# Attention with routing on one core: order of DVE's step, lags of the routing stages, and the bank of the ranks

## The chip, the core and the metric

The kernel runs on one core of one Trainium2 chip. A core has TensorE (PE, with weight loads shown apart as PEld), VectorE (DVE), ScalarE (ACT), GpSimd (POOL) and SyncE (SP, which here only issues DMAs). Each engine works through its own list of instructions in order; they meet through semaphores. The metric is the device time of one execution in microseconds (us).

## The reference, cut to what matters

Two layers of a gated cross-attention block, in float32, on 32 x 64 = 2048 tokens of width 256. The part that the change touches is the first attention and the choice of experts behind it:

```python
# first attention: 32 heads' worth of channels in groups, softmax(5 * qn^T kn) v with unit-length q and k
qk = ALPHA * jnp.einsum('bhdq,bhdk->bhqk', qn, kn)
out = jnp.einsum('bhqk,bhdk->bhdq', jax.nn.softmax(qk, axis=-1), vh)
x = x + jnp.tanh(g_xattn[0]) * out
# routing: 32 experts, the best 6 for each token
scores = jax.nn.sigmoid(layernorm(x) @ gate_w)
topk_w, topk_i = jax.lax.top_k(scores, TOP_K)
topk_w = topk_w / (jnp.sum(topk_w, axis=-1, keepdims=True) + 1e-20)
```

The expert products, the shared expert, the second attention and the second feed-forward follow; the change leaves them as they are.

## The kernel before, in words

The tokens are 16 tiles of 128 rows (`NT` = 16). `head_attention` runs the first attention as a software pipeline of `STEPS` = 23 steps. In step k each engine does its part for several tiles at once, each with its own lag. The helper `staggered` writes the steps out: within a step the order of the stages in the list is the engine's order, and nothing is reordered later.

For a tile t the way is: DVE `norm` (step t), POOL `squares` (t), PE `sum_heads` and, for t < 8, `turn_context` (t), DVE `floor` (t + 1), ACT `invert` (t + 1, between its exponentials 3 and 4), POOL `high` and DVE `scale` (t + 2), DVE `low` and POOL `fill` (t + 3), a DMA of the tile out to `split_dram` and eight DMAs back in head order (SP's `store` and `load_heads`), PE `score` and ACT `exponential` in eight units w = 0 to 7 (t + 5), PE `weigh` of unit w three units later (`LATE`, so its last three fall into step t + 6), and DVE `finish` (t + 7), which reads the weighed sums from one of two PSUM banks (`mix`), divides and adds the result to X through `add_parts` (POOL for tiles 0 to 8, DVE from tile 9, `SUMMED`).

PE's `weigh` of unit 0 of a tile waits until the tile two before has left its `mix` bank (`out_ready`, set by `finish`): in step k it is the tile k - 5, and it needs `finish` of tile k - 7, of the same step.

The routing, `route_parts`, rides along in the same steps with tiles in pairs (chunks, `CT` = 2): DVE `stats` and ACT `rstd`, DVE `norm` (of the route, line 822), PE `turn`, ACT `keep_turned`, PE `score` (line 775), ACT `exponential` (line 801), then on DVE the choice of six experts (`sigmoid`, `largest`, `strike`, `weigh`), PE `rank` (how many earlier tokens went to the same expert), DVE `place_keys`, `largest_keys`, `match`, `list_weights`, and POOL `send`, six indirect DMAs a tile. What the 23 steps do not reach is done in the next block, `finish_dispatch`, where the expert weights are loaded, split in two parts by ACT and DVE, and the shared expert is computed.

DVE's order in a step before is: `norm`, route's `norm` and `place_keys`, `low`, `sigmoid` and `largest_keys`, `scale`, `largest` and `match`, `finish`, `strike` and `list_weights`, `floor`, `weigh`, `stats`. ACT runs `rstd` after its unit 6, the copies of turned rows after unit 7, the route's exponentials after unit 2. PE runs the ranks after unit 2. `turned`, `logits` and `ranks` of the route lie in PSUM bank 7; `sums` of the attention is bank 6.

Of the kernel before, what the change touches and what calls it, by code (L numbers as in the profile page):

```python
# [10 lines left out]
ACT = mybir.ActivationFunctionType  # L11
# [3 lines left out]
P = 128  # L15
BATCH, SEQ, D = 32, 64, 256
# [197 lines left out]
def head_attention(nc, c, i, ctx_of_route, split_dram, x_dram, ct_dram, spare_rows):  # L214
# [8 lines left out]
    with ExitStack() as ctx:  # L223
# [4 lines left out]
        SLOTS = 4  # L228
        route = route_parts(nc, ctx_of_route, c, i)
        x_ready = route.x_ready  # L230
# [19 lines left out]
        xn_ready, square_ready, sums_ready = sem("xn_ready"), sem("square_ready"), sem("sums_ready")  # L250
        floored_ready, inverse_ready, log_ready = sem("floored_ready"), sem("inverse_ready"), sem("log_ready")
        unit_ready, high_ready, split_ready = sem("unit_ready"), sem("high_ready"), sem("split_ready")
# [69 lines left out]
        @block.gpsimd  # L322
        def _(pool):
            def squares(t, r4):
                r = r4 % 2
                context_wait(pool, t)
                pool.wait_ge(xn_ready, t + 1)
                if past(t, 2):
                    pool.wait_ge(sums_ready, t - 1)
                nc.gpsimd.tensor_tensor(square[:, r, :, :], both[:, t, :, :], both[:, t, :, :], ALU.mult).then_inc(square_ready, 1)  # L330

            def high(t, r4):
                r = r4 % 2
                pool.wait_ge(inverse_ready, t + 1)
                if past(t, 2):
                    pool.wait_ge(stored, 16 * (t - 1))

                nc.gpsimd.tensor_tensor(split[:, r, :, 0, :], both[:, t, :, :], inverse[:, r, :, :], ALU.mult).then_inc(high_ready, 1)

            def fill(t, r4):  # L340
                if isinstance(t, int) and t <= 4:
                    pool.wait_ge(turned_out, t // 2 + 1 if t < 4 else NT // 2)
                if past(t, SLOTS):
                    pool.wait_ge(weighed, UNITS * (t - SLOTS + 1))
                for m in range(PER_QUAD):
                    last = nc.gpsimd.tensor_copy(vals[:, r4, :, m, :, 8 * m:8 * m + HEAD], c.CT5[:, t, :, :, m, :])
                last.then_inc(vals_ready, 16)

            staggered(flat([(2, high), (0, squares), (3, fill)]), 0, 7)
            route.prepare_gpsimd(pool)  # L350
            staggered(flat([(2, high), (0, squares), (3, fill)]) + [(AHEAD + 2, SUMMED, lambda t: add_parts(nc.gpsimd, pool, t))]
                      + route.gpsimd(pool), 7, STEPS)

        @block.tensor
        def _(pe):
# [53 lines left out]
            for w in range(UNITS):  # L409
                stages += flat([(AHEAD, score(w)), (AHEAD + (w < LATE), weigh((w - LATE) % UNITS))])  # L410
                if w == 0:
                    stages += scores_of_route
                if w == 2:
                    stages += ranks_of_route
                if w == 5:
                    stages += flat([(0, sum_heads), (0, turn_context)]) + turns_of_route
# [3 lines left out]
        def _(act):  # L420
# [27 lines left out]
            for w in range(UNITS):  # L448
                stages += flat([(AHEAD, exponential(w))])
                if w == 2:  # L450
                    stages += exps
                if w == 3:
                    stages += flat([(1, invert)])
                if w == 5:
                    stages += flat([(0, keep_turned)])
                if w == 6:
                    stages += rstds
                if w == 7:
                    stages += copies
            staggered(stages, 0, STEPS)  # L460

        @block.vector
        def _(dve):
# [30 lines left out]
            def finish(t, r4):  # L494
# [18 lines left out]
                if t >= SUMMED:  # L513
                    if t == SUMMED:
                        dve.wait_ge(x_ready, SUMMED)
                    add_parts(nc.vector, dve, t)

            r0, r1, r2, r3, r4, r5 = route.vector(dve)
            staggered(flat([(0, norm)]) + r0 + flat([(3, low)]) + r1 + flat([(2, scale)]) + r2 + flat([(AHEAD + 2, finish)]) + r4
                      + flat([(1, floor)]) + r5 + r3, 0, STEPS)  # L520

# [154 lines left out]

def route_parts(nc, ctx, c, i):

# [6 lines left out]
    PAD = 2  # L685
    STATS, NORM, CHOOSE, RANK, SEND = 8, 10, 14, 15, 16
    last = lambda ch: CT * ch + CT - 1
    r = Core()
    gw, xt = sb("gw", [P, KT, EXPERTS]), sb("xt", [P, 2, KT, P])
    r.xt = xt  # L690
    small = sb("small", [P, 4, CT, EXPERTS])
    exp_z, comb, key = small[:, 0:2, :, :], small[:, 2, :, :], small[:, 3, :, :]
    slots = sb("slots", [P, NT, TOP], I32)
# [27 lines left out]
    logits = c.ps[:, 7, D:D + CT * EXPERTS].rearrange("p (t e) -> p t e", e=EXPERTS)  # L721
    ranks = c.ps[:, 7, D + P:D + P + CT * EXPERTS].rearrange("p (t e) -> p t e", e=EXPERTS)
    tiles = lambda ch: slice(CT * ch, CT * (ch + 1))
# [35 lines left out]
    def tensor(pe):  # L759
        def turn(t):  # L760
            pe.wait_ge(s.xn_ready, t + 1)
            if t >= CT:
                pe.wait_ge(s.exp_ready, t // CT)
            if t >= 5:
                pe.wait_ge(s.ranks_read, (t - 3) // CT)
            for k in range(KT):
                mm = nc.tensor.transpose(turned[:, k, :], c.XS[:, t, k * P:(k + 1) * P], c.ident[:, :])
            mm.then_inc(s.x_turned, 1)
# [18 lines left out]

        return [(NORM + 1, NT, score)], per_chunk(RANK, rank), [(NORM, NT, turn)]

    def scalar(act):  # L790
# [6 lines left out]
        def exponential(ch):  # L797
            act.wait_ge(s.logit_ready, CT * (ch + 1))
            if ch >= 2:
                act.wait_ge(s.step, 15 * (ch - 2) + 2)  # L800
            nc.scalar.activation(exp_z[:, ch % 2, :, :], logits, ACT.Exp, scale=-1.0).then_inc(s.exp_ready, 1)

# [5 lines left out]

        return per_chunk(STATS + last(0), rstd), per_chunk(NORM + 1 + last(0), exponential), [(NORM, NT, keep_turned)]

    def vector(dve):
# [13 lines left out]
        def sigmoid(ch):  # L825
# [4 lines left out]
            dve.wait_ge(s.exp_ready, ch + 1)  # L830
            e = exp_z[:, ch % 2, :, :]
            nc.vector.tensor_scalar(e, e, 1.0, None, ALU.add).then_inc(s.step, 1)
# [61 lines left out]
        def list_weights(ch):  # L894
# [75 lines left out]
def finish_dispatch(nc, c, i, route, begin):  # L970
# [4 lines left out]
    with ExitStack() as ctx:  # L975
# [141 lines left out]
        def _(dve):  # L1117
# [5 lines left out]
            def multiply(t):  # L1123
                dve.wait_ge(silu_ready, t + 1)
                if t >= 2:
# [3 lines left out]
            groups = route.vector(dve)  # L1129
            half = len(groups) // 2  # L1130
            rest_of(sum(groups[:half], []) + [(begin, DURING // 2, lambda n: low(2 * n))] + sum(groups[half:], [])
                    + [(begin, DURING // 2, lambda n: low(2 * n + 1))])
# [864 lines left out]
```

## Time and profile before

| what | us |
|---|---|
| median of 3 runs (lowest to highest) | 966.79 (962.86 to 967.74) |
| the profiled execution | 967.52 |
| its span, first to last instruction | 965.8 |
| mean granted TensorE clock over the span | 0.801 of full |
| PE busy in the span | 710.3 (74%) |
| DVE busy | 536.1 (56%) |
| ACT busy | 415.7 (43%) |
| POOL busy | 344.6 (36%) |

The busy shares are averages over stages that have different limits; the stage of the change takes about the first 274 us. The granted clock is 1.00 where the chip lets PE run at 2.4 GHz and 0.50 where at 1.2 GHz; a value between is a stretch with both. A row of the timeline gives the start and the duration of an instruction (or of several alike, with their count), and in brackets how long its engine had been idle and what ended that.

### The profile page before, as it was taken

The page shows a single profiled execution, that of the slowest core. Times are in us where ns is not written, and L with a number is a line of the kernel's source. Part 1 is how long each engine was busy: PE and PEld are TensorE (multiplying, and loading weights), DVE is VectorE, ACT ScalarE, POOL GpSimd, SP SyncE. Part 2 cuts the span into 40 slices and gives each one's busy share as a digit, 9 for nine tenths or more (in the row PEclk, how much of TensorE's full clock was granted, in tenths as well). Part 3 has the DMA queues.
Part 4 walks back from the last instruction along what each step waited for, and adds up shares of the span by engine and source line. Part 5 has one row for each costly group of instructions (what it writes and reads, how often), then busy time and mean ns, then how long its engine had stood idle before and what let it go on. Part 6 is the DMA issues. An engine that isn't in the chain of part 4 may idle for free. (4 is left out here: it accounts for less than half of the span.)

```text
span 965.8 us, 16200 instructions
## 1 busy us (share of the span) xinstructions
PE 710.3 (74%) x4569; PEld 474.3 (49%) x4569; DVE 536.1 (56%) x1350; ACT 415.7 (43%) x795; POOL 344.6 (36%) x433
## 2 busy tenths in 40 slices
PE   2798986697611544869999999970495989969997
PEld 1332322122210222548888888860253768747775
DVE  5567654545568511115656666544798547864443
ACT  2597775454213422324445444430224445363222
POOL 4655433343267730005555555561112032120000
PEclk9698887555555676969999999985655989979999
DMA  5223322251158775134554545508853000000001
GB/s 175 83 83 98 123 61 96 96 186 52 46 174 228 216 206 141 38 93 140 152 152 142 165 143 153 146 7 318 264 211 140 0 1 1 0 1 1 22 22 43
DMA packets 98797, 106.69 MB, mean 110 GB/s; under 512 B 33718, under 2 KB 87051, under 8 KB 98081
## 3 DMA queue, kind: packets, MB, share of 16 engines
q1 hardware_dynamic: 85376, 77.82, 27.2%
q0 software_dynamic: 10752, 25.84, 7.3%
q10 hardware_dynamic: 2592, 2.10, 0.7%
q8 instruction: 38, 0.62, 0.3%
q14 instruction: 39, 0.31, 0.1%
HBM read 67.17 MB, written 47.13 MB: 118 GB/s over the span
## 5 line engine op out<-in xcount | busy, mean ns | idle before, releaser
L1192 POOL DMA_INDIRECT yt_dram<-XS,target x128 | 125.9, 984 | 176.6 <-ACT XS L1277 113.3
L443 ACT ACTIVATE probs<-ps 128x1024 f32<-128x1024 f32 x128 | 125.3, 1028 | 48.7 <-PE ps L386 47.0
L401 PE MATMUL ps<-probs,vals 128*32 128x256 f32 x1024 | 105.7, 496 | 31.7 <-DVE part L511 31.7
L754 POOL DMA_INDIRECT xs_dram<-XS,slots x96 | 98.7, 1028 | 72.7 <-DVE XS L897 44.7
L653 PE MATMUL ps<-big,xh 128*128 x256 | 77.7, 303 | 6.7 <-issue 6.7
L654 PE MATMUL ps<-big,xh 128*128 x256 | 73.4, 287 | 0.0
L655 PE MATMUL ps<-big,xl 128*128 x256 | 71.6, 280 | 0.0
L386 PE MATMUL ps<-q,k 32*128 32x256 f16 x512 | 60.2, 322 | 4.3 <-ACT probs L443 2.9
L1286 DVE TENSOR_TENSOR xl<-ps,xh 128x512 fp32r<-128x512 f32 x64 | 44.3, 692 | 26.6 <-ACT xh L1256 25.7
L1046 PE MATMUL ps<-shared_w,xt 128*128 128x384 f32 x64 | 33.1, 652 | 34.5 <-ACT xt L1082 34.5
L653 PEld LDWEIGHTS ps<-big,xh 128*128 128x128 f32 x256 | 50.4, 197 | 14.4 <-issue 14.3
L401 PEld LDWEIGHTS ps<-probs,vals 128*32 128x32 f32 x1024 | 23.2, 122 | 69.0 <-issue 55.7
L1389 DVE TENSOR_REDUCE summed_parts<-parts_in 128x256 f32<-128x1536 f32 x16 | 43.5, 2755 | 17.4 <-DMA shared_in<-shared_dram 17.4
L1120 DVE TENSOR_TENSOR big<-raw,big 128x640 fp32r<-128x640 f32 x32 | 26.4, 827 | 48.2 <-ACT big L1076 48.2
L1076 ACT CAST big<-raw 128x640 fp32r<-128x640 f32 x32 | 23.2, 724 | 68.5 <-DMA raw<-L_ffn_wd 68.4
L1262 ACT ACTIVATE silu<-ps 128x192 f32<-128x192 f32 x64 | 21.1, 330 | 68.8 <-PE ps L655 68.8
L655 PEld LDWEIGHTS ps<-big,xl 128*128 128x128 f32 x256 | 50.5, 197 | 0.0
L654 PEld LDWEIGHTS ps<-big,xh 128*128 128x128 f32 x256 | 50.4, 197 | 0.2
L1298 DVE TENSOR_TENSOR al<-ps,ah 96x256 fp32r<-96x256 f32 x64 | 26.9, 421 | 39.4 <-ACT ah L1268 39.3
L386 PEld LDWEIGHTS ps<-q,k 32*128 32x128 f16 x512 | 15.3, 97 | 64.8 <-issue 42.8
L1208 PE MATMUL ps<-ident,XS 128*128 128x128 f32 x256 | 40.4, 282 | 7.5 <-DMA XS<-xs_dram 7.5
L1884 ACT ACTIVATE hid<-ps,b_up 128x512 f32<-128x512 f32 x32 | 21.7, 688 | 50.7 <-PE ps L655 50.6
(273 smaller groups left out, 1788.5 us busy)
## 6 DMA issues: line engine op xcount, KB each, us to landing
XS<-xs_dram SPq DMA_DIRECT2D x128, 134.5 KB
parts_in<-yt_dram SPq DMA_DIRECT2D x16, 768.0 KB, 5.6
xs_dram<-xs_dram SPq DMA_DIRECT2D x32, 134.5 KB
split_dram<-split SPq DMA_DIRECT2D x16, 256.0 KB
k<-split_dram SPq DMA_DIRECT2D x64, 64.0 KB, 2.3
q<-split_dram SPq DMA_DIRECT2D x64, 64.0 KB, 2.3
raw<-L_ffn_wg SPq DMA_DIRECT2D x32, 96.0 KB, 2.6
raw<-L_ffn_wu SPq DMA_DIRECT2D x32, 96.0 KB, 2.7
```

The lines of the kernel that those rows point to most:

```text
L386: mm = nc.tensor.matmul(scores(w % 2)[:, h, k, :], k4[rows, r4, j, k * P:(k + 1) * P], q4[rows, r4, j, :], start=(k == 0), stop=(k == KT - ...
L401: mm = nc.tensor.matmul(mix(r)[32 * j:32 * j + 32, mine // 2, :], vals[:, r4, k, mine, j, :], probs[:, w - k + j // 2, j % 2, k, :], start ...
L443: nc.scalar.activation(probs[:, w, :, :, :], scores(w % 2), ACT.Exp, scale=ALPHA).then_inc(exped, 1)
L653: nc.tensor.matmul(out, lh, rh, start=first, stop=False)
L654: nc.tensor.matmul(out, lh, rl, start=False, stop=False)
L655: return nc.tensor.matmul(out, ll, rh, start=False, stop=last)
L754: nc.gpsimd.indirect_dma_start(out=c.xs_dram, out_offset=bass.IndirectOffsetOnAxis(ap=slots[:, t, j:j + 1], axis=0), in_=c.XS[:, t, :], in ...
L1046: mm = nc.tensor.matmul(gu(t), xt[:, t % 2, k, :], sw[:, k, 0:2 * F_SH], start=(k == 0), stop=(k == KT - 1))
L1192: nc.gpsimd.indirect_dma_start(out=c.yt_dram, out_offset=bass.IndirectOffsetOnAxis(ap=target[:, s // 2 % META, s % 2 * 2 + n:s % 2 * 2 + n ...
L1208: mm = nc.tensor.transpose(turn(s)[:, n, k, :], xt[:, s % XT, n, k * P:(k + 1) * P], c.ident[:, :])
L1286: nc.vector.tensor_tensor(xl[:, s % 2, :, :, :], turn(s), xh[:, s % 2, :, :, :].bitcast(F32), ALU.subtract).then_inc(xl_ready, 1)
L1389: nc.vector.tensor_reduce(summed[:, t % 2, :], parts_in[:, t % RING, :, :].rearrange("p j d -> p d j"), AX.X, ALU.add).then_inc(part_sum, 1)
```

## The change

- DVE's step begins with `finish`, then `floor`, `norm`, `low`, `scale`; all of the routing comes behind, in two groups (`stats`, the four parts of the choice, `place_keys`, `largest_keys`; then the route's `norm`, `match`, `list_weights`).
- The routing's lags: `stats` one step earlier (8 to 7), the route's `norm` 10 to 9, `turn` stays at 10 (a step behind the norm), the choice 14 to 16, the ranks 15 to 17, the sends 16 to 18.
- ACT's `rstd` moves to unit 1 of the step after the statistics, its copies from unit 7 to unit 5; PE's route scores move from unit 0 to unit 1, the ranks from unit 2 to unit 4.
- The ranks use PSUM bank 6, once the attention's last `sums` has been read; PE's `turn` no longer waits for ranks that were read, nor `rank` for the route's exponentials. The route's exponentials get four buffers instead of two.
- POOL's order from step 7 on: `fill` and `add_parts` first, then `high`, `squares`, then the sends. `fill` waits for the turned context tile by tile.

```diff
@@ head_attention
-            staggered(flat([(2, high), (0, squares), (3, fill)]) + [(AHEAD + 2, SUMMED, lambda t: add_parts(nc.gpsimd, pool, t))]
-                      + route.gpsimd(pool), 7, STEPS)
+            staggered(flat([(3, fill)]) + [(AHEAD + 2, SUMMED, lambda t: add_parts(nc.gpsimd, pool, t))]
+                      + flat([(2, high), (0, squares)]) + route.gpsimd(pool), 7, STEPS)
...
-                if w == 0:
+                if w == 1:
                     stages += scores_of_route
-                if w == 2:
+                if w == 4:
                     stages += ranks_of_route
...
+                if w == 1:
+                    stages += rstds
...
                 if w == 5:
-                    stages += flat([(0, keep_turned)])
-                if w == 6:
-                    stages += rstds
-                if w == 7:
-                    stages += copies
+                    stages += flat([(0, keep_turned)]) + copies
...
-            r0, r1, r2, r3, r4, r5 = route.vector(dve)
-            staggered(flat([(0, norm)]) + r0 + flat([(3, low)]) + r1 + flat([(2, scale)]) + r2 + flat([(AHEAD + 2, finish)]) + r4
-                      + flat([(1, floor)]) + r5 + r3, 0, STEPS)
+            first, second = route.vector(dve)
+            staggered(flat([(AHEAD + 2, finish), (1, floor), (0, norm), (3, low), (2, scale)]) + first + second, 0, STEPS)
@@ route_parts
-    STATS, NORM, CHOOSE, RANK, SEND = 8, 10, 14, 15, 16
+    STATS, NORM, TURN, CHOOSE, RANK, SEND = 7, 9, 10, 16, 17, 18
+    LOGITS = 4
...
-    ranks = c.ps[:, 7, D + P:D + P + CT * EXPERTS].rearrange("p (t e) -> p t e", e=EXPERTS)
+    ranks = c.ps[:, 6, 0:CT * EXPERTS].rearrange("p (t e) -> p t e", e=EXPERTS)
...
-            if t >= 5:
-                pe.wait_ge(s.ranks_read, (t - 3) // CT)
...
             if ch == 0:
                 pe.wait_ge(s.made, 14)
+                pe.wait_ge(floored_ready, NT)
+            else:
+                pe.wait_ge(s.ranks_read, ch)
             pe.wait_ge(s.run_ready, CT * (ch + 1))
-            pe.wait_ge(s.exp_ready, min(ch + 2, CH))
...
-        return per_chunk(STATS + last(0), rstd), per_chunk(NORM + 1 + last(0), exponential), [(NORM, NT, keep_turned)]
+        return per_chunk(STATS + last(0) + 1, rstd), per_chunk(TURN + 1 + last(0), exponential), [(TURN, NT, keep_turned)]
...
-        return ([(NORM, NT, norm)] + per_chunk(R, place_keys), per_chunk(C, sigmoid) + per_chunk(R, largest_keys),
-                per_chunk(C, largest) + per_chunk(R, match), [(STATS, NT, stats)],
-                per_chunk(C, strike) + per_chunk(R, list_weights), per_chunk(C, weigh))
+        return ([(STATS, NT, stats)] + per_chunk(C, sigmoid) + per_chunk(C, largest) + per_chunk(C, strike) + per_chunk(C, weigh)
+                + per_chunk(R, place_keys) + per_chunk(R, largest_keys), [(NORM, NT, norm)] + per_chunk(R, match)
+                + per_chunk(R, list_weights))
```

## Rows read from the trace of the kernel before

**Rows 1.** Waits by engine from 80 to 260 us: total, times, longest.

```profile
DVE small L873 <- PE ps L785: 40.4, 4, 11.6
DVE XS L822 <- ACT rstd L795: 37.2, 6, 7.7
PE ps L401 <- DVE part L511: 31.7, 7, 7.2
ACT floored L432 <- DVE floored L477: 18.4, 5, 7.3
```

**Rows 2.** PE's turn at the bank, steps 18 and 19 (timeline).

```profile
228.56 1.08 PE L401 MATMUL ps<-probs,vals 128*32 128x256 f32 x8 [5.87 <-DVE part L511]
```

**Rows 3.** DVE's timeline, 222 to 244 us: start, duration, engine, line, [idle before].

```profile
222.19 0.22 DVE L873 TENSOR_TENSOR small<-ps,base 128x64 f32<-128x64 f32 x1 [11.55 <-PE ps L785]
...
224.25 0.48 DVE L499 TENSOR_SCALAR tmp<-ps,high_rows 128x256 f32<-128x256 f32 x1
...
229.25 0.55 DVE L897 TENSOR_REDUCE XS<-wide 128x12 f32<-128x384 f32 x1
...
235.75 0.38 DVE L832 TENSOR_SCALAR small<-small 128x64 f32<-128x64 f32 x1
...
237.17 0.47 DVE L499 TENSOR_SCALAR tmp<-ps,high_rows 128x256 f32<-128x256 f32 x1
...
242.18 0.08 DVE L850 MATCH_VALUE_LOAD rest<-best,sig 128x8 f32 x1
...
243.52 0.42 DVE L814 BATCH_NORM_STATS2 route_bn<-X 128x6 f32<-128x256 f32 x1
```

**Rows 4.** Stretches of 5 us: length, PE, PEld, DVE, ACT, POOL busy, clock, DMA.

```profile
100.00:105.00 5.00, 5.00 (x62) 1.67 (x59) 0.00 (x0) 4.79 (x7) 0.55 (x1) 1.00 0.38 102
...
110.00:115.00 5.00, 3.08 (x40) 0.90 (x36) 4.85 (x11) 3.79 (x6) 1.46 (x2) 0.89 0.29 91
...
215.00:220.00 5.00, 5.00 (x40) 1.80 (x36) 0.00 (x0) 2.90 (x4) 0.00 (x0) 0.50 0.31 121
```

**Rows 5.** ACT's timeline: exponentials in steps 6 to 8, 11 and 12, 20.

```profile
55.38 5.62 ACT L443 ACTIVATE probs<-ps 128x1024 f32<-128x1024 f32 x6
...
64.44 5.62 ACT L443 ACTIVATE probs<-ps 128x1024 f32<-128x1024 f32 x6
...
99.02 1.06 ACT L443 ACTIVATE probs<-ps 128x1024 f32<-128x1024 f32 x1
...
108.59 3.10 ACT L443 ACTIVATE probs<-ps 128x1024 f32<-128x1024 f32 x3
...
249.52 1.02 ACT L443 ACTIVATE probs<-ps 128x1024 f32<-128x1024 f32 x1 [0.53 <-PE ps L386]
```

**Rows 6.** The start of the pipeline (timelines of DVE, POOL and PE).

```profile
18.93 0.69 DVE L477 TENSOR_SCALAR floored<-ps 128x512 f32<-128x512 f32 x1 [3.06 <-PE ps L373]
...
23.61 1.48 DVE L491 TENSOR_TENSOR split<-unit,split 128x512 f16<-128x512 f32 x1
...
30.74 1.09 POOL L330 TENSOR_TENSOR square<-both 128x512 f32<-128x512 f32 x1
...
27.71 2.07 PE L373 MATMUL ps<-square,ones 128*128 128x512 f32 x2 [0.69 <-POOL square L330]
...
36.07 0.41 PE L386 MATMUL ps<-q,k 32*128 32x256 f16 x8 [1.26 <-DMA q<-split_dram]
```

**Rows 7.** POOL's timeline in step 12.

```profile
113.36 0.73 POOL L287 TENSOR_TENSOR part<-part 128x256 f32<-128x256 f32 x1 [5.93 <-DVE part L511]
...
115.37 1.73 POOL L338 TENSOR_TENSOR split<-both,inverse 128x512 f16<-128x512 f32 x1 [0.47 <-ACT inverse L435]
```

**Rows 8.** The end of the attention and the next block (timelines of DVE and POOL).

```profile
271.73 0.18 DVE L816 BATCH_NORM_AGGREGATE stats<-route_bn 128x2 f32<-128x6 f32 x1
...
316.65 0.18 DVE L926 TENSOR_TENSOR rest<-ps,base 128x32 f32<-128x32 f32 x1
...
347.75 0.97 POOL L754 DMA_INDIRECT xs_dram<-XS,slots  x1 [0.30 <-issue]
```

More of the change, by code:

```diff
@@ L228, in head_attention @@
         SLOTS = 4
-        route = route_parts(nc, ctx_of_route, c, i)
+        floored_ready = ctx_of_route.enter_context(nc.semaphore("floored_ready"))
+        route = route_parts(nc, ctx_of_route, c, i, floored_ready)
         x_ready = route.x_ready
@@ L250, in head_attention @@
         xn_ready, square_ready, sums_ready = sem("xn_ready"), sem("square_ready"), sem("sums_ready")
-        floored_ready, inverse_ready, log_ready = sem("floored_ready"), sem("inverse_ready"), sem("log_ready")
+        inverse_ready, log_ready = sem("inverse_ready"), sem("log_ready")
         unit_ready, high_ready, split_ready = sem("unit_ready"), sem("high_ready"), sem("split_ready")
@@ L340, in fill @@
             def fill(t, r4):
-                if isinstance(t, int) and t <= 4:
-                    pool.wait_ge(turned_out, t // 2 + 1 if t < 4 else NT // 2)
+                if t % 2 == 0:
+                    pool.wait_ge(turned_out, t // 2 + 1)
                 if past(t, SLOTS):
@@ L674, in flat, with route_parts @@
     return [(lag, NT, lambda t, f=f: f(t, t % 4)) for lag, f in stages]
-def route_parts(nc, ctx, c, i):
+def route_parts(nc, ctx, c, i, floored_ready):
     sb, sem = scope(nc, ctx)
@@ L690, in route_parts @@
     r.xt = xt
-    small = sb("small", [P, 4, CT, EXPERTS])
-    exp_z, comb, key = small[:, 0:2, :, :], small[:, 2, :, :], small[:, 3, :, :]
+    small = sb("small", [P, LOGITS + 2, CT, EXPERTS])
+    exp_z, comb, key = small[:, 0:LOGITS, :, :], small[:, LOGITS, :, :], small[:, LOGITS + 1, :, :]
     slots = sb("slots", [P, NT, TOP], I32)
@@ L786, in rank @@
             mm.then_inc(s.ranked, 1)
-        return [(NORM + 1, NT, score)], per_chunk(RANK, rank), [(NORM, NT, turn)]
+        return [(TURN + 1, NT, score)], per_chunk(RANK, rank), [(TURN, NT, turn)]
     def scalar(act):
@@ L798, in exponential @@
             act.wait_ge(s.logit_ready, CT * (ch + 1))
-            if ch >= 2:
-                act.wait_ge(s.step, 15 * (ch - 2) + 2)
-            nc.scalar.activation(exp_z[:, ch % 2, :, :], logits, ACT.Exp, scale=-1.0).then_inc(s.exp_ready, 1)
+            if ch >= LOGITS:
+                act.wait_ge(s.step, 15 * (ch - LOGITS) + 2)
+            nc.scalar.activation(exp_z[:, ch % LOGITS, :, :], logits, ACT.Exp, scale=-1.0).then_inc(s.exp_ready, 1)
         def keep_turned(t):
@@ L830, in sigmoid @@
             dve.wait_ge(s.exp_ready, ch + 1)
-            e = exp_z[:, ch % 2, :, :]
+            e = exp_z[:, ch % LOGITS, :, :]
             nc.vector.tensor_scalar(e, e, 1.0, None, ALU.add).then_inc(s.step, 1)
@@ L1129, in _ @@
             groups = route.vector(dve)
-            half = len(groups) // 2
-            rest_of(sum(groups[:half], []) + [(begin, DURING // 2, lambda n: low(2 * n))] + sum(groups[half:], [])
+            rest_of(groups[0] + [(begin, DURING // 2, lambda n: low(2 * n))] + groups[1]
                     + [(begin, DURING // 2, lambda n: low(2 * n + 1))])
```

## The prediction

> **What bounds the kernel now.** The change touches the first attention, so I read that stretch alone, in four views: waits, then the timelines of the waiting engines, then the clock of the stretches, then the exponentials as a ruler of the steps.
>
> The waits from 80 to 260 us [rows 1] form a ring of four engines. DVE waits 37.2 us for `rstd`, which ACT runs behind its unit 6, and 40.4 us for ranks from PE. Both stand ahead of `finish` and `floor` in DVE's step. ACT waits 18.4 us for `floor` between its units 3 and 4; PE waits 31.7 us for `finish`, at `weigh` of unit 0. So an engine waits for what the other does late in the same step, and that other is itself held behind a third. One case in full: DVE sits 11.55 us until PE has the ranks, then runs six small operations, and only at 224.25 begins `finish` [rows 3]; PE, whose next tile needs that bank, stands for 5.87 us until 228.56 [rows 2]. The inputs of that `finish` had been ready a step earlier.
>
> The second cost is the clock. With PE back to back, 62 matmuls fit in 5 us at full clock and 40 at half [rows 4]: a unit takes 0.9 us (six exponentials in 5.62 us [rows 5]) or 0.9 x 62/40 = 1.4 to 1.55. A stretch with 3.08 us of PE busy out of 5 is one in which the clock fell [rows 4]. From 172 us on it is 0.50 to the end of the attention, also where PE never pauses [rows 4].
>
> The ruler [rows 5]: undisturbed, a step takes 64.44 - 55.38 = 9.06 us, and with routing, undisturbed, 108.59 - 99.02 = 9.57. But from unit 6 of step 7 (64.44) to the last exponential's end (250.54) it is 186.1 us for 13 steps and the last two units of another: over 14 us a step.
>
> **Steps 7 to 20, the main term.** After the change every result that DVE takes from ACT or PE is from a step before, except the ranks. I follow DVE. The weighed sums for `finish` of step k are complete when PE is three units into step k - 1; DVE's work up to step 15 is `finish` (4.2 us, 224.25 to 228.4 [rows 2, 3]), `floor`, `norm`, `low`, `scale` at 0.4 to 0.7 each [rows 6], statistics 0.55 and the route's norm 0.35: about 7.5, less than a step. So DVE runs about 6 us ahead of ACT, and `floor` is done some 5 us before ACT wants it: the 18.4 us go, and with them the wait for `rstd`, whose reader is now the end of the step. What is late next is ACT itself: eight exponentials at 0.9, `invert` 1.35, a copy 0.3, the short routing functions 0.2 to 0.5: 8.9 to 9.57. I take 1.8 for the rest of step 7, 8.7 for steps 8 and 9, 8.9 for step 10, and 9.4 for steps 11 to 16: 1.8 + 17.4 + 8.9 + 56.4 = 84.5.
>
> From step 17 `invert` is over and ACT needs 8.0. Now DVE carries chunks. Per pair of steps: twice `finish` with its additions (5.0, 224.25 to 229.25), statistics and norm (0.9), once the choice (1.4 from 235.75 to 237.17, 1.3 from 242.18 to 243.52) and once the ranks' part (2.06 from 222.19 to 224.25, and 0.6 for the lists) [rows 3]: 17.2, or 8.6 a step. And one wait within a step remains: `place_keys` comes 5.5 us into DVE's step, `rank` after four units of PE, 4.2 us into ACT's. DVE, 6 us ahead, gives its lead away there. It then needs 3.0 us more, begins step 18 about 7.25 into step 17, frees the bank 4.2 later, 3.4 into step 18, where PE asks at 2.4: PE stands about 1 us, of which 0.8 reach ACT. The same repeats in steps 19 and 20. Steps 17 to 20: 8.0 + 3 x 8.85 = 34.6.
>
> Sum: 84.5 + 34.6 = 119.1 against 186.1: **67.0 us less**. Bounds: 9.06 or 9.57 for all of steps 8 to 16 gives 81.5 to 86.1 in place of 82.7, so -1 to +3; the bank waits between none and 2 us give -3 to +4.
>
> **The start, steps 0 to 6.** Here the new order costs. `floor(k - 1)` now stands ahead of `norm(k)`, so a tile's chain is serial: `floor` 0.69, `norm` 0.4, `squares` 1.09, sum of heads 2.07 at half clock [rows 6], about 4.4 with hand-overs, where floors were on average 3.8 apart. Worse, `low(0)`, at 23.61 before, comes behind `floor(2)`. Following the chain from the first `floor` at 18.93: floors at about 23.2 and 27.5, `norm(3)` 0.7 behind, `low(0)` at 28.5. That is 4.9 late; `fill(0)`, on which the loads wait too, moves by only 2, so a part of it is hidden. The first scores wait for the DMA of these rows [rows 6], at 36.07 before; I put them at 40.0. Later steps have 8 us of lead on these loads, so the loss is neither made up nor repeated: **+3.9**, between +2 and +6.
>
> **The end of the attention.** Before, DVE ended the block at 271.9 [rows 8], 21.4 after the last exponential. After, it enters step 21 some 1.2 us ahead of ACT's end and does step 21 (5.0 + 0.55 + 3.0) and step 22 (5.0 + 0.55 + 2.8) without a wait for ACT or PE: 15.7 after the last exponential. **-5.7**, between -9 and 0.
>
> **The next block.** Lags of two more steps push work out of the attention. POOL: twelve sends more at 1.27 us [rows 8], 15 us; before they ended at 348.7, while the shared expert goes on to 417, so they stay covered: 0 (were that cover gone: 15). DVE: one rank part and one choice more, less one statistics and one norm, about 4.4 us ahead of `place_vector` (316.65 [rows 8]), on which the later weight splits wait. Some falls into DVE's pauses while weights land, but the last rank part (2.7) follows the last split alone: **+4**, between 0 and +8.
>
> Edits that cost nothing: the own bank and the four buffers only remove waits; `fill` ahead on POOL uses input of an earlier step.
>
> **Sum.** -67.0 + 3.9 - 5.7 + 4 = -64.8. The profiled execution took 967.52, 0.7 over the median; so 902.7, and 902 on the median's scale. I say **903**.
>
> **The rivals.**
>
> *The clock falls in steps 17 to 20.* The bank wait of about 1 us in three steps leaves PE busy some 70% of its surroundings; at 3.08 of 5 the clock fell [rows 4]. Up to step 15 each rise in the trace followed a sum of heads or a turn. Behind step 15 there is none, and in 215 to 220, as in the 20 us around it, PE ran without a pause at 0.50 [rows 4]. By this a fall there is for good: a step then costs 13.6 to 14 instead of 8.85, two or three times, less what DVE's tail no longer has to wait: +11, 914. Chance 0.22. The Trainium skill ("TensorE: Matmul & The Clock Gate", Part 1: The HAM clock gate) says that "the default state is throttled, and activity releases the throttle". By that page sustained matmuls would bring the clock back, and such a fall would cost one step, +5, 908; the row of 215 to 220 speaks against it, so this gets 0.06.
>
> *The waits move.* ACT's `rstd` at unit 1 waits for DVE's statistics, these for `add_parts` on POOL, and behind ACT in program order are the exponentials. If DVE has no lead, each routed pair of steps loses several us again and the clock goes with it, so half the gain is left: 935. For it: all of the ring is still there. Against it: the lead of 6 us. Chance 0.12.
>
> *The clock alone is the bound.* The stalls go, but PE stays at half clock from step 10: eleven steps of 14 instead of the 166.7 us that steps 10 to 20 took. -13 + 3.9 - 5.7 + 4 gives 957. Against it: 100 to 105 shows a routed step at 1.00 [rows 4]. Chance 0.04.
>
> *Slower: POOL's order makes `squares` late.* `squares(k)` now stands behind `add_parts`, which waits for `finish` of the same step, and behind `high`. Its chain is 4.2 + two additions of 0.73 + `high` 1.3 to 1.73 + 1.09 [rows 6, 7], about 8.3 from DVE's start. With the lead of 6 us the squares are there 2.2 us into ACT's step; PE wants them at 4.7. The point is thus 2.5 us: if DVE's lead is under 3.5 us, PE stops at every sum of heads, the clock falls in each step, and steps 7 to 20 take about 15 each. 14 x 15 = 210 instead of some 193 (steps 7 to 20): +17 + 3.9 + 4 = 992. Chance 0.04. That the start loses more than worked out is within the range, as the later steps do not depend on it.
>
> **How the numbers follow.** Forecast as worked out, clock held: 0.52, on its own 893 to 913. Fall for good 0.22 (907 to 922), fall and recovery 0.06, waits move 0.12, clock alone 0.04, slower 0.04. The range leaves out the last two and most of "waits move": 888 to 928, the lower end for the bounds of start, end and next block together. A measurement here tells about 0.5% from no change, 5 us. Faster by more than that: 0.94; within it: 0.02 (a remnant of the last two cases); slower: 0.04.
>
> **What would show it.** Right: exponentials 9.0 to 9.6 us apart per step up to 16, below 9 from 17; the wait of `floored` for `floor` and of line 822 for `rstd` near nothing; clock 1.00 from 50 us to the attention's end; first scores at 39 to 41; last exponential near 187; DVE's place work near 253. DVE's wait for ranks stays, at some 1 to 5 us each, and PE's for the bank at about 1. Wrong: a clock of 0.50 behind step 16; gaps at the sum of heads; first scores at 36 or past 43; a next block that is over 8 us longer, or that ends with POOL's sends.

## The result, and the profile after

| what | before | after |
|---|---|---|
| median (lowest to highest), us | 966.91 (962.86 to 967.74) | 903.25 (902.51 to 910.57) |
| ratio, 95% interval | | 0.9367 (0.932 to 0.9413) |
| the profiled execution, us | 967.52 | 910.57 |
| its span, us | 965.8 | 908.6 |

The forecast was 903, range 888 to 928. The profiled execution is the slowest of the four behind the median (a fifth on record took 904.94), so its sum is made against 910.57, not against the median. Lines are renumbered by the change: `finish` is L498 to L510, `floor` L476, `low` L490, `exponential` L444, the attention's `score` and `weigh` L387 and L402, `place_keys` L872, the route's norm L821, `rank` L783 and L784.

The waits of the kernel after from 80 to 260 us (total, times, longest), beside [rows 1]:

```profile
DVE small L872 <- PE ps L784: 13.4, 5, 4.7
...
DVE XS L821 <- ACT rstd L794: 6.1, 4, 1.7
```

The 40.4 us of DVE for the ranks are 13.4, the 37.2 for `rstd` 6.1. Of the five waits for ranks only two, 2.90 and 1.38, now lie ahead of the last exponential; before it were three, of 8.59, 10.27 and 11.55. ACT's 18.4 us for `floor` have left the list, and PE's 31.7 us for `finish` are two waits of 1.9 us in all, shown below. So the ring is open.

ACT's timeline, the ruler beside [rows 5]: unit 6 of steps 11, 12 and 13, and the last exponential of the attention.

```profile
103.36 3.79 ACT L444 ACTIVATE probs<-ps 128x1024 f32<-128x1024 f32 x4
...
112.62 3.79 ACT L444 ACTIVATE probs<-ps 128x1024 f32<-128x1024 f32 x4
...
121.90 3.79 ACT L444 ACTIVATE probs<-ps 128x1024 f32<-128x1024 f32 x4
...
194.01 1.02 ACT L444 ACTIVATE probs<-ps 128x1024 f32<-128x1024 f32 x1 [0.52 <-PE ps L387]
```

From row to row a routed step takes 9.26 and 9.28 us here. Counted from unit 0 of a step to unit 0 of the next (step 20 to the end of its last exponential), steps 6 to 20 took, before: 9.05, 9.06, 8.59, 9.02, 15.16, 9.58, 13.96, 9.51, 15.06, 19.99, 14.40, 21.32, 14.02, 20.19, 13.50; after: 9.03, 9.07, 8.59, 9.00, 8.85, 9.27, 9.26, 9.27, 9.26, 9.27, 9.27, 8.11, 9.06, **12.86, 13.49**. The last two ran wholly or in part at half clock. Step lengths below are counted in this way. The stretches of 5 us of the kernel after (columns as in [rows 4]):

```profile
100.00:105.00 5.00, 4.77 (x56) 1.65 (x52) 4.93 (x8) 4.97 (x8) 1.99 (x3) 1.00 0.36 103
160.00:165.00 5.00, 4.08 (x56) 1.63 (x52) 4.82 (x10) 3.92 (x6) 3.85 (x4) 1.00 0.28 97
170.00:175.00 5.00, 4.00 (x44) 1.45 (x40) 4.15 (x7) 3.40 (x6) 3.78 (x5) 0.77 0.72 219
175.00:180.00 5.00, 5.00 (x46) 1.39 (x42) 3.99 (x15) 2.95 (x5) 1.39 (x2) 0.50 0.89 334
```

The seventh entry, the clock, is 1.00 from 49.9 to 172.7 us and 0.50 from there to the attention's end, though PE is busy for 5.00 of 5 us from 175 on. PE's timeline shows the two bank waits, in steps 18 and 19; the second ends where the clock falls:

```profile
163.70 0.64 PE L402 MATMUL ps<-probs,vals 128*32 128x256 f32 x8 [0.92 <-DVE part L510]
...
172.84 1.08 PE L402 MATMUL ps<-probs,vals 128*32 128x256 f32 x8 [1.00 <-DVE part L510]
```

The same group of eight matmuls takes 0.64 at full clock and 1.08 at half. Behind both waits stands this pair in DVE's timeline, here between DVE's steps 17 and 18: the ranks come late, and the next `finish` begins when the work behind `place_keys` is through.

```profile
156.21 0.23 DVE L872 TENSOR_TENSOR small<-ps,base 128x64 f32<-128x64 f32 x1 [2.90 <-PE ps L784]
...
159.38 0.47 DVE L498 TENSOR_SCALAR tmp<-ps,high_rows 128x256 f32<-128x256 f32 x1
```

Where the time went, in us against before, with two of the runs below beside it (the kernel after once more, and the same with the ranks behind PE's unit 1). The stretches end at unit 6 of step 7, at the last exponential, where POOL's clearing of a buffer opens the next block, at `place_vector`, and at the end.

| stretch | predicted | after | after, again | ranks at unit 1 |
|---|---|---|---|---|
| start, to unit 6 of step 7 | +3.9 | +3.2 | +2.0 | +1.1 |
| steps 7 to 20 | -67.0 | -58.7 | -63.7 | -69.7 |
| end of the attention | -5.7 | -6.2 | -5.9 | -4.3 |
| next block to `place_vector` | +4 | +3.5 | +3.4 | +3.0 |
| the rest | 0 | +1.0 | -0.1 | +0.6 |
| span | -64.8 | -57.2 | -64.3 | -69.4 |

### The profile page after: what moved, and what is told of

Same layout as the page of the kernel before. It is cut to its first block and busy times, and to the rows that moved or that the text cites. A ratio compares the mean times of both kernels' runs of the same rounds, so it can differ in the third digit from the quotient of the medians.

```text
span 908.6 us, 16203 instructions
## 1 busy us (share of the span) xinstructions
PE 680.6 (75%) x4569; PEld 468.7 (52%) x4569; DVE 536.2 (59%) x1350; ACT 412.8 (45%) x795; POOL 347.7 (38%) x433
## 5 line engine op out<-in xcount | busy, mean ns | idle before, releaser
L444 ACT ACTIVATE probs<-ps 128x1024 f32<-128x1024 f32 x128 | 122.8, 1033 | 10.1 <-PE ps L387 8.5
L402 PE MATMUL ps<-probs,vals 128*32 128x256 f32 x1024 | 89.6, 427 | 1.9 <-DVE part L510 1.9
L387 PE MATMUL ps<-q,k 32*128 32x256 f16 x512 | 53.5, 292 | 5.7 <-ACT probs L444 5.1
L1387 DVE TENSOR_REDUCE summed_parts<-parts_in 128x256 f32<-128x1536 f32 x16 | 43.5, 2756 | 17.7 <-DMA shared_in<-shared_dram 17.7
L1206 PE MATMUL ps<-ident,XS 128*128 128x128 f32 x256 | 40.4, 282 | 7.5 <-DMA XS<-xs_dram 7.5
L1905 DVE CAST hh<-hid 128x512 fp32r<-128x512 f32 x32 | 13.6, 426 | 52.0 <-ACT hid L1882 51.9
L387 PEld LDWEIGHTS ps<-q,k 32*128 32x128 f16 x512 | 14.9, 94 | 56.6 <-ACT probs L444 32.0
```

Of the source, the lines that this page charges most:

```text
L387: mm = nc.tensor.matmul(scores(w % 2)[:, h, k, :], k4[rows, r4, j, k * P:(k + 1) * P], q4[rows, r4, j, :], start=(k == 0), stop=(k == KT - ...
L402: mm = nc.tensor.matmul(mix(r)[32 * j:32 * j + 32, mine // 2, :], vals[:, r4, k, mine, j, :], probs[:, w - k + j // 2, j % 2, k, :], start ...
L444: nc.scalar.activation(probs[:, w, :, :, :], scores(w % 2), ACT.Exp, scale=ALPHA).then_inc(exped, 1)
L1206: mm = nc.tensor.transpose(turn(s)[:, n, k, :], xt[:, s % XT, n, k * P:(k + 1) * P], c.ident[:, :])
L1387: nc.vector.tensor_reduce(summed[:, t % 2, :], parts_in[:, t % RING, :, :].rearrange("p j d -> p d j"), AX.X, ALU.add).then_inc(part_sum, 1)
```

## Experiments

Theory A is the prediction's: what cost the time was the order within DVE's step, with `finish` and `floor` behind waits for ACT and PE; what is left is the one wait within a step, `place_keys` for the ranks, which gives `finish` late, makes PE wait for its bank and drops the clock for good. Rival B: the lags and buffers (results used a step later, the ranks' own bank) did it, whatever the order. Rival C: the clock alone was the bound, and the stalls only its sign.

**The kernel after, again.** No edit.

> The changed kernel once more. Its first profiled execution (910.6 us) lost the clock at 172.7 us, in step 19, and steps 19 and 20 took 12.9 and 13.5 us; the other executions took 902.5 to 903.7. Theory A (the fall in step 19 follows from the 1 us in which PE waits for the bank): whether a given execution falls depends on how the waits lie, so this execution may hold the clock, with steps 19 and 20 near 9 us and about 902; if it falls again, near 903 to 910. Theory B (behind step 15 the clock cannot be held, whatever the waits): it falls here too before the last exponential, at 172 or later, in every execution.

903.67 us (899.88 to 906.5), ratio 0.9346 (0.9314 to 0.9378). In its profiled execution, 903.47, the clock held for a step more: it fell at 181.0, in step 20, again at a bank wait. PE's timeline, with the bank wait of the step before, and the stretches there:

```profile
171.64 0.64 PE L402 MATMUL ps<-probs,vals 128*32 128x256 f32 x8 [1.02 <-DVE part L510]
...
180.90 1.05 PE L402 MATMUL ps<-probs,vals 128*32 128x256 f32 x8 [0.92 <-DVE part L510]
```

```profile
175.00:180.00 5.00, 4.98 (x64) 1.75 (x62) 4.75 (x10) 4.64 (x6) 2.65 (x3) 1.00 0.87 324
180.00:185.00 5.00, 4.10 (x33) 0.89 (x33) 4.68 (x24) 3.13 (x5) 3.78 (x5) 0.60 0.40 138
```

Steps 17 to 20 took 38.5 us in place of 43.5, and the start was 1.2 shorter: 6.2 of the 7.1 us between the two profiled executions. So at which of the waits the clock goes differs between executions of one kernel, and the size of the wait does not settle it: it held through 1.02 us at 171.64 here and through 0.92 in step 18 of both, and fell at 1.00 and 0.92. What decides between waits of this size stays open.

**The ranks behind PE's unit 1 instead of 4.** This takes away what is late for `place_keys`. It was run twice.

```diff
                 if w == 1:
-                    stages += scores_of_route
-                if w == 4:
-                    stages += ranks_of_route
+                    stages += scores_of_route + ranks_of_route
```

> The changed kernel with PE's ranks behind unit 1 of the step instead of unit 4. Theory A: DVE keeps its lead over ACT, its wait for ranks goes from 1.4 to 4.7 us each to under 1, PE no longer waits for the bank in steps 18 and 19, the clock stays at 1.00 to the last exponential, which ends near 186 us instead of 195; time 893 to 897. Theory B: the waits go, the clock still falls near 172 us, steps 19 and 20 stay over 12 us; time 901 to 904.

> The changed kernel with early ranks, again, beside the next one on the same chip. Theory: the clock holds to the last exponential in this execution too; 898 to 901.

899.31 (898.39 to 901.36) and 898.87 (897.35 to 900.68); ratios 0.9311 (0.9295 to 0.9327) and 0.9313 (0.9288 to 0.9339). In the first one's DVE timeline the ranks are there when `place_keys` begins (no idle time in brackets), PE has no bank wait, and the clock is 1.00 from 46.7 to 186.6, behind the last exponential at 181.93:

```profile
169.37 0.19 DVE L870 TENSOR_TENSOR small<-ps,base 128x64 f32<-128x64 f32 x1
```

```profile
170.00:175.00 5.00, 5.00 (x67) 1.64 (x63) 4.75 (x14) 5.00 (x7) 2.46 (x3) 1.00 0.98 358
```

Steps 17 to 20 are 8.01, 8.12, 8.11 and 8.34, in the second run 8.00, 8.12, 8.11 and 8.35. With the wait the fall goes too, which is theory A. Against the two medians of the kernel after these are 3.9 to 4.8 us lower. That is still over the 893 to 897 I expected, though the last exponential came earlier than the 186 I expected: the end of the attention saved only 4.3 us here, against 6.2 in the kernel after.

**The ranks behind unit 6.** The other way: the same wait made longer.

```diff
-                if w == 4:
+                if w == 6:
                     stages += ranks_of_route
```

> The changed kernel with PE's ranks behind unit 6 of the step instead of unit 4, the other way from early ranks. Theory A (the ranks set when DVE comes free, this sets the bank wait, and the bank wait the fall of the clock): DVE's first wait for ranks grows from 2.9 to about 4.7 us, PE's bank wait in step 18 from under 1 to 2 to 3 us, the clock falls in step 18 (160 to 166 us) and stays at half to the last exponential, which ends at 198 to 204; time 908 to 920. Theory B (the clock falls for lack of sums of heads, whenever): fall near 172 to 181 as in the changed kernel, time 902 to 911.

913.35. `place_keys` waits 5.06 us where it had waited 2.90, and the first bank wait is 3.07 where it had been 0.92 (DVE's and PE's timelines):

```profile
156.40 0.23 DVE L872 TENSOR_TENSOR small<-ps,base 128x64 f32<-128x64 f32 x1 [5.06 <-PE ps L784]
```

```profile
163.88 1.08 PE L402 MATMUL ps<-probs,vals 128*32 128x256 f32 x8 [3.07 <-DVE part L510]
```

The clock falls there, at 163.5, a step before the kernel after loses it, and steps 18 to 20 take 14.73, 14.24 and 13.49. With the ranks moved both ways the fall follows the wait: none in the two profiles without it, and the first wait already costs the clock where it is 3.07. At waits near 1 us it falls at some and not at others.

**DVE's order alone,** on the kernel before: `finish`, `floor`, `norm`, `low`, `scale` ahead, lags, bank, ACT's, PE's and POOL's order as before.

```diff
-            staggered(flat([(0, norm)]) + r0 + flat([(3, low)]) + r1 + flat([(2, scale)]) + r2 + flat([(AHEAD + 2, finish)]) + r4
-                      + flat([(1, floor)]) + r5 + r3, 0, STEPS)
+            staggered(flat([(AHEAD + 2, finish), (1, floor), (0, norm), (3, low), (2, scale)]) + r0 + r1 + r2 + r4 + r5 + r3, 0, STEPS)
```

> The kernel before with DVE's step reordered alone (finish, floor, norm, low, scale first, the route's groups behind in their old sequence); lags, units, POOL's order and banks as before. Theory A (what counts is that finish and floor stand ahead of the waits): nearly the whole gain is there, steps 9.0 to 9.6 us up to step 16, time 895 to 912. Rival (the results must be used a step later): DVE's waits for rstd and for ranks stay inside the step, the clock falls again between 90 and 172 us, time 925 to 950.

912.5 in one execution, beside 966.61 and 903.67 on the same chip: 54 of the change's 63 us. Steps 6 to 16 take 8.6 to 9.7, steps 17 to 20 11.45, 11.98, 14.24 and 13.49; the clock falls at 163.4. What the old lags and places cost shows in PE's timeline of step 17 and the start of step 18, a bank wait and then a wait for the copied rows. The second begins at ACT: `rstd` waits 1.42 us for DVE's statistics, and the step's last exponential and the copy stand behind `rstd` in ACT's order (PE's timeline, then ACT's):

```profile
154.04 0.64 PE L401 MATMUL ps<-probs,vals 128*32 128x256 f32 x8 [0.93 <-DVE part L511]
...
161.60 0.63 PE L774 MATMUL ps<-gw,xt 128*128 128x32 f32 x4 [1.89 <-ACT xt L806]
```

```profile
159.84 0.29 ACT L792 ACTIVATE rstd<-stats,eps 128x2 f32<-128x2 f32 x1 [1.42 <-DVE stats L815]
```

**The lags, the bank and the other engines' orders without DVE's order,** on the kernel after. In the old order `finish` stands behind `place_keys`, so the ranks went behind unit 2, where the kernel before has them.

```diff
                 if w == 1:
                     stages += scores_of_route
-                if w == 4:
+                if w == 2:
                     stages += ranks_of_route
...
-            first, second = route.vector(dve)
-            staggered(flat([(AHEAD + 2, finish), (1, floor), (0, norm), (3, low), (2, scale)]) + first + second, 0, STEPS)
+            route.vector(dve)
+            r0, r1, r2, r3, r4, r5 = route.pieces
+            staggered(flat([(0, norm)]) + r0 + flat([(3, low)]) + r1 + flat([(2, scale)]) + r2 + flat([(AHEAD + 2, finish)]) + r4
+                      + flat([(1, floor)]) + r5 + r3, 0, STEPS)
...
```

Left out here is `route.pieces`, the routing's six groups as the kernel before has them.

> The changed kernel with DVE's old order in a step (finish and floor behind norm, the route's norm, place_keys and the choice) and the ranks behind unit 2, as they must then be; lags, POOL's order and the other units as changed. Theory A: in odd steps the route's norm waits at the head of DVE's step for rstd at unit 1 and place_keys for ranks at unit 2, so finish and floor are late, ACT waits 3 to 5 us for floor every second step and the clock falls: 935 to 960. Rival (the lags carry the gain): 903 to 915.

966.6 in one execution, the time of the kernel before: rival B falls, and I had given these parts too much as well (935 to 960). The waits from 80 to 260 us are the old ones again, that for `rstd` longer than before (56.4 against 37.2), and routed steps alternate near 17 and 9 us:

```profile
DVE XS L823 <- ACT rstd L796: 56.4, 6, 14.4
...
PE ps L402 <- DVE part L510: 34.8, 6, 7.3
...
ACT floored L433 <- DVE floored L476: 18.2, 4, 4.6
```

So the lags and the rest are worth some 9 us behind the right order (912.5 against the median of 903.67; only 2 against the kernel after's slowest execution), and nothing without it. Which of the stages moved ahead in DVE's step carries most, `finish` or `floor`, was not run.

**POOL's old order,** on the kernel after.

```diff
-            staggered(flat([(3, fill)]) + [(AHEAD + 2, SUMMED, lambda t: add_parts(nc.gpsimd, pool, t))]
-                      + flat([(2, high), (0, squares)]) + route.gpsimd(pool), 7, STEPS)
+            staggered(flat([(2, high), (0, squares), (3, fill)]) + [(AHEAD + 2, SUMMED, lambda t: add_parts(nc.gpsimd, pool, t))]
+                      + route.gpsimd(pool), 7, STEPS)
```

> The changed kernel with POOL's old order (high, squares, fill, add_parts, sends). Theory: POOL has slack in both orders, the steps up to 16 stay 8.6 to 9.3 us; add_parts comes up to 3 us later, which only the statistics at the end of DVE's step see; time 900 to 908. Rival (the additions must come first, or DVE waits for X at the statistics and loses its lead): DVE's wait for X of 1 us or more a step, PE's wait for the bank over 1 us and a fall of the clock before step 18, time 910 to 925.

925.6, some 15 and 22 us over the two profiled executions of the kernel after: not the 900 to 908 of my theory but its rival. The waits from 80 to 182 us:

```profile
POOL square L331 <- DVE both L468: 30.0, 6, 5.3
...
DVE route_bn L813 <- POOL X L290: 15.0, 7, 2.2
```

POOL stands at `squares` until DVE's `norm`, which now comes behind `finish` and `floor`; the additions stand behind `squares` on POOL, and DVE's statistics, a step earlier than before, wait for them. That is a new ring, of DVE and POOL, in which DVE loses its lead: steps 12 to 16 take 9.3 to 13.6 us, and the clock falls at 118.2 and, for good, at 155.8. With DVE's order alone POOL had its old order too, and there the ring was not: from 80 to 182 us POOL waited 5.1 us at `squares`, and DVE's statistics did not wait for X. So POOL's order is needed once the new lags join DVE's order; that it is for the earlier statistics is argued from these waits, not run by itself.

**The ranks back in bank 7,** on the kernel after, with the waits that this needs (the next turn for ranks that were read, the ranks for the route's exponentials).

```diff
-    ranks = c.ps[:, 6, 0:CT * EXPERTS].rearrange("p (t e) -> p t e", e=EXPERTS)
+    ranks = c.ps[:, 7, D + P:D + P + CT * EXPERTS].rearrange("p (t e) -> p t e", e=EXPERTS)
...
+            if t >= 7:
+                pe.wait_ge(s.ranks_read, (t - 5) // CT)
...
-                pe.wait_ge(floored_ready, NT)
...
             pe.wait_ge(s.run_ready, CT * (ch + 1))
+            pe.wait_ge(s.exp_ready, min(ch + 3, CH))
```

> The changed kernel with the ranks back in bank 7 and the waits that order this (turn waits until earlier ranks were read, rank until the route's exponentials two chunks ahead have been computed). Theory: with the new lags these waits end at once, so the own bank is worth nothing by itself: steps as in the changed kernel, 898 to 906. Rival (the own bank removes a wait on the path): PE waits at turn in odd steps from 17 on, the clock falls in step 17 or 18, time 908 to 918.

908.89, over the 898 to 906 expected, as this execution too lost the clock in step 19. Its span is 906.9 against 908.6, and the steps are those of the kernel after, with the fall at 172.8 and the last exponential at 195.01 against 195.03. With the new lags the own bank is worth nothing that this one execution shows.

**Sums of heads added to steps 17 to 20 of the kernel before,** to see the clock by itself. Their results are read by nobody.

```diff
+            def extra(n):
+                if n == 0:
+                    pe.wait_ge(floored_ready, NT)
+                nc.tensor.matmul(sums, c.ones8[:, :], square[:, 1, :, :].rearrange("p a t -> p (a t)"), start=True, stop=True)
...
-                    stages += flat([(0, sum_heads), (0, turn_context)]) + turns_of_route
+                    stages += flat([(0, sum_heads), (0, turn_context)]) + [(NT + 1, AHEAD - 1, extra)] + turns_of_route
```

> The kernel before with one sum of heads more in each of steps 17 to 20 (its result is not read; the sums bank is free by then). It tells the stalls from the clock. Theory A (behind step 15 the clock stays at half because nothing but scores and weighing runs there): the clock rises again in steps 17 to 20 as it did in steps 10 to 15, steps 17 and 19 go from 20 to 21 us towards 15, steps 18 and 20 from 13.5 to 14 towards 10; last exponential 225 to 238 instead of 250.5; time 942 to 956. Rival (the clock stays low for another reason, or the stalls alone keep it low): 0.50 from 172 us on as before, the added work costs 1 to 2 us a step, time 968 to 975.

959.06, 7 us under the kernel before; less than I had expected (942 to 956). PE's timeline has one of the added sums and a bank wait behind it; the stretches around them and the next sum follow:

```profile
197.16 2.08 PE L379 MATMUL ps<-square,ones 128*128 128x512 f32 x2
...
208.21 1.08 PE L406 MATMUL ps<-probs,vals 128*32 128x256 f32 x8 [2.55 <-DVE part L516]
```

```profile
195.00:200.00 5.00, 5.00 (x28) 1.43 (x20) 0.02 (x1) 1.75 (x2) 3.78 (x5) 0.50 0.25 92
200.00:205.00 5.00, 5.00 (x62) 1.80 (x60) 3.10 (x12) 4.60 (x8) 3.93 (x4) 0.90 0.47 167
205.00:210.00 5.00, 2.45 (x28) 0.68 (x24) 4.83 (x16) 2.02 (x4) 3.88 (x4) 0.78 0.54 179
...
215.00:220.00 5.00, 5.00 (x70) 1.94 (x68) 0.00 (x0) 4.70 (x6) 0.00 (x0) 1.00 0.26 102
```

In steps 17 to 20 the clock rose four times, at 201.0, 214.7, 231.7 and 245.4, each time behind an added sum, where the kernel before has no rise. It was lost again each time, from 207.8 on, in the stretch with the bank wait shown (205 to 210: PE busy 2.45). The steps took 22.55, 14.51, 18.09 and 12.45 against 21.32, 14.02, 20.19 and 13.50: 1.4 us less in all, and the last exponential ends 2.7 us earlier. With the waits in place a better clock is worth little: PE reaches its bank sooner and stands there (2.55 us at 208.21). And in the run with the ranks behind unit 6, steps 19 and 20, wholly at 0.50 and without a bank wait, took 14.24 and 13.49, where steps 17 and 19 of the kernel before took 21.32 and 20.19: so some 7 and 6 us of these are waits, whatever the clock. Rival C falls.

**The start regained?** Three runs on top of the early ranks: `norm` ahead of `floor` in DVE's step, then `norm` and `low` ahead of `floor`, twice.

```diff
-            staggered(flat([(AHEAD + 2, finish), (1, floor), (0, norm), (3, low), (2, scale)]) + first + second, 0, STEPS)
+            staggered(flat([(AHEAD + 2, finish), (0, norm), (1, floor), (3, low), (2, scale)]) + first + second, 0, STEPS)
```

```diff
-            staggered(flat([(AHEAD + 2, finish), (1, floor), (0, norm), (3, low), (2, scale)]) + first + second, 0, STEPS)
+            staggered(flat([(AHEAD + 2, finish), (0, norm), (3, low), (1, floor), (2, scale)]) + first + second, 0, STEPS)
```

> The changed kernel with the ranks behind unit 1, and DVE's norm ahead of floor. Theory on the start (floor ahead of norm makes each tile's chain serial): floors of steps 1 to 4 come 3.4 to 4.4 us apart as before the change instead of 3.7 to 4.7, low of tile 0 at 24 to 25.5 us instead of 26.6 to 28.7, first scores no later than before (36.0); 1 to 2 us less than with early ranks alone (899.3): 897 to 898.5. Rival (the start is set by the fill and the DMA of the rows, not by DVE's order): first scores unchanged at 36.5 to 38, time 899 to 900.

> The changed kernel with early ranks and DVE's step as finish, norm, low, floor, scale. Norm alone ahead of floor left low of tile 0 at 27.2 us and the first scores at 37.0. Theory on the start (low of tile 0 is late because floor of tile 2 stands ahead of it): low at 23.5 to 24.5, first scores at 35.7 to 36.2 as before the change; 0.5 to 1.5 us less than 898.4: 896.5 to 898. Rival (fill of tile 0 and the DMA set the first scores): 36.5 to 37, time 898 to 899.5.

> Early ranks with norm and low ahead of floor, again: three of its four times were 895.3 to 900.7, one was 918.7. Theory (the first scores come about 0.6 us earlier, and no more): median 0.3 to 2 us under that of early ranks alone, 896.5 to 899.5. Rival (low ahead of floor makes DVE wait for POOL's high in some executions, and the clock falls): several times over 905, median above that of early ranks alone.

With `norm` first: 898.4 (897.44 to 900.03); `low(0)` still at 27.2 us, first scores at 36.97 (36.71 with early ranks alone): nothing. With `low` first too: 898.26 (895.26 to 918.68) and 898.19 (895.73 to 918.93). `low(0)` is at 24.48 (23.61 before the change) and the first scores at 36.16 (36.07 before), and the best execution of all is among them. But in the medians this is about 1 us or less (without the longest execution of each, 895.83 and 897.97, the latter 0.9 under early ranks alone on the same chip), no more than a measurement can tell, and one execution in each of these two runs took 918.7 or 918.9, against none above 901.4 in the 13 executions with early ranks and one of the other two orders. The second run's profile is of that one. Its clock falls at 148.7, in step 16, where no bank wait is. PE's timeline and the stretch, and then the stretch of the early ranks alone:

```profile
146.10 0.39 PE L387 MATMUL ps<-q,k 32*128 32x256 f16 x4 [0.72 <-ACT probs L442]
...
148.30 0.39 PE L387 MATMUL ps<-q,k 32*128 32x256 f16 x4 [0.32 <-ACT probs L442]
148.62 1.08 PE L402 MATMUL ps<-probs,vals 128*32 128x256 f32 x8
```

```profile
145.00:150.00 5.00, 3.96 (x45) 1.16 (x42) 4.86 (x8) 4.98 (x7) 1.27 (x1) 0.87 0.19 55
```

```profile
145.00:150.00 5.00, 3.97 (x54) 1.20 (x49) 4.82 (x10) 5.00 (x7) 1.27 (x1) 1.00 0.26 73
```

In step 16 ACT still runs `invert`, for which PE pauses, and no sum of heads is left. The same two pauses, within 0.01 us, are in the profiled executions of the early ranks and of the kernel after, which kept the clock there; PE's busy time in the stretch is the same. What decides stays open; so does whether the order has to do with it, as two in ten executions against none in thirteen may be chance. A sum of heads added in step 16 was not tried. The 22 us between the two outcomes are more than this order can gain, so the version I would keep is the early ranks alone.

## Why the prediction came out as it did

The median is 0.3 us from the forecast, but by a sum in which misses cancel. In the forecast's own case the clock holds through steps 17 to 20, and it held in neither profiled execution of the kernel after, nor with the ranks back in bank 7. A clock of 0.50 behind step 16 is one of the prediction's own signs of being wrong.

- **The bound** was read rightly. The ring of waits and the point where it opens, DVE's order, is what the runs show: 54 of 63 us from that order alone, none from the rest alone.
- **Steps 7 to 16**: 83.9 us in both profiled executions against 84.5 worked out from ACT's busy time; the wait of 18.4 us for `floor` is gone, and the remaining `rstd` wait (6.1) holds nobody, as DVE is ahead there.
- **The wait in steps 17 to 20** was predicted with its place and its size, "PE stands about 1 us": 0.92 and 1.00. Step 18 took 9.06 against 8.85.
- **The step that failed** is the one behind it, "Forecast as worked out, clock held: 0.52" against "The clock falls in steps 17 to 20 ... 914. Chance 0.22". I had the wait, and I had the row by which a lost clock does not come back there, and still made the held clock the likelier. It fell at 172.7, 172.8 and 181.0, at such a wait each time. Steps 17 to 20 took 43.5 and 38.5 in the two profiled executions of the kernel after, not 34.6. With the ranks early and the wait gone they take 32.6: it is the wait that has to go, not only its size that has to be small.
- **Why the median fits all the same**: in the execution of 903.47 the steps 17 to 20 cost 3.9 more than forecast, and the start 1.9 and steps 7 to 16 0.6 less, the rest about 1 less. That these cancel is luck. A fall in step 19 gives 910.57, near the rival's 914. That most other executions lose the clock in step 20 is what their times suggest; they were not profiled.
- **The rule about the clock**: the row 175 to 180 of the kernel after has PE busy for 5.00 of 5 us at 0.50, and so it stays to the attention's end, some 20 us; in the runs it rose in those steps only behind the added sums. The Trainium skill ("TensorE: Matmul & The Clock Gate", Part 1: The HAM clock gate) has "activity releases the throttle"; by that a fall costs a step, 5 us in the prediction. The measurement decides: here that activity did not release it, and a fall costs all that follows. One reading behind the rival was wrong: "Up to step 15 each rise in the trace followed a sum of heads or a turn. Behind step 15 there is none." Sums of heads end there, but the route's turns go on in steps 16 to 20 of the kernel before (L767, at 177.15, 198.47, 212.49, 232.68 and 246.70), and no rise follows them:

```profile
212.49 0.69 PE L767 MATMUL ps<-ident,XS 128*128 128x128 f32 x2
```

What is left ahead of each rise of that stage in the kernel before is the sum of heads (rises at 96.8, 120.7, 144.6 and 165.1, sums at 93.86, 117.14, 142.19 and 161.53), and the added sums bear that out.
- **The start** was mis-sized. `low(0)` came at 28.70, worked out as 28.5, but the first scores at 38.41 (37.57 and 36.71 in the other two profiles), not 40.0. SP's timeline before and after shows where the rest was hidden:

```profile
25.12 0.34 SPq L297 DMA_DIRECT2D split_dram<-split  x1
...
28.98 2.65 SPq L304 DMA_DIRECT2D k<-split_dram  x4
```

```profile
29.41 0.34 SPq L298 DMA_DIRECT2D split_dram<-split  x1
...
31.53 2.65 SPq L305 DMA_DIRECT2D k<-split_dram  x4
```

The store went out 4.29 later, the first load behind it only 2.55, since it had waited 3.86 behind the store before and waits 2.12 now. I had said that a part is hidden and then booked 3.9 of 4.9. Between 36.7 and 38.4 it is also the clock of the first 40 us, which is not at the same places in each execution (floors 4.68 apart where a sum of heads takes 2.08, 3.73 where it takes 1.13).
- **The end and the next block**: the end came out at -6.2 and -5.9 against -5.7, the next block and the rest together at +4.5 and +3.3 against +4. The added sends stay covered: they end at 301.9, and the loads of the experts' tiles, which come after the shared expert, are issued from 362.7 on.
- **"Edits that cost nothing"** was right for the bank and wrong in its reason for POOL: with the old order there the change gives back 15 to 22 us. The rival "POOL's order makes `squares` late" looked at the right engine and at the wrong side of it: late `squares` were not what the new order costs, but late additions are what the old order would cost.

## What to carry to other kernels

In a hand-written pipeline look in each engine's step for what others wait for, and put the stage that frees another engine's buffer ahead of every stage that waits; here a longer lag was worth something only behind that. A wait of 1 us on TensorE, whose granted clock can fall with it, is not to be priced at 1 us: see whether the stretch behind it ever regained its clock in the trace, and if not, price all that is left of the stage. And an order that looks free on one engine has to be looked at together with the lags that rely on it.

## What was not expected of the hardware

Where PE had no pause, the attention's matmuls without a sum of heads among them kept whichever level of the clock they met: 1.00 from 153 to 182 us with the early ranks, 0.50 from 173 to 195 in the kernel after, both with stretches in which PE is busy for 5.00 of 5 us. The same two pauses of 0.72 and 0.32 us in step 16 cost the clock in one profiled execution and not in the others, at a price of some 20 us of 898.
